# First attention of a two-layer fp32 model: the order of the query and key transposes, the scores and the weighted sums on TensorE and ScalarE

### Which function is being tuned?

```python
q, k, v = l2norm(q), l2norm(k), l2norm(v)
sim  = einsum('bhid,bhjd->bhij', q, k)
attn = square(relu(1.0 - r * (1.0 - sim)))
aggr = einsum('bhij,bhjd->bhid', attn, v)
out  = tanh_norm(aggr) * tanh(silu(gates)) * exp(ls_hws)
```

### What does the change do?

In step 5 both engines place tile 7's scores (on ScalarE, their relu) between the second and the third group of transposes. In step 7 the first two groups of half 1 stand ahead of the last weighted sum; behind it come the next head's scores of tile 0, the third group, and the scores of tile 1. The scores of tile 0 now wait for the read of the second group; the wait for the third group's read is at tile 4 of the next turn. The matmuls, transposes and copies are the same in number and size.

```diff
-        def transposes_qk(n, half, base):
+        def transposes_qk(n, half, base, fs=(0, 1, 2)):
             pe.wait_ge(s_qks, 2 * n + half + 1)
-            for f in range(3):
+            for f in fs:
                 pe.wait_ge(s_free, base + f + 1)
...
         def similar(n, e, j):
             pe.wait_ge(s_aff, NT * n + j + 1)
+            if j == HALF and not (isinstance(n, int) and n == 0):
+                pe.wait_ge(s_free, fill_base(n, True) + 2)
...
                 if after and j == 5:
-                    transposes_qk(n + 1, 0, qk_base)
+                    transposes_qk(n + 1, 0, qk_base, (0, 1))
                 if j < NT - 2:
                     similar(n, e, j + 2)
+                if after and j == 5:
+                    transposes_qk(n + 1, 0, qk_base, (2,))
                 if after and j == NT - 1:
-                    transposes_qk(n + 1, 1, qk_base + 3)
-                    pe.wait_ge(s_free, qk_base + 6 + 2)
-                    similar(n + 1, 1 - e, 0)
+                    transposes_qk(n + 1, 1, qk_base + 3, (0, 1))
                 aggregate(n, e, j)
             if after:
+                pe.wait_ge(s_free, qk_base + 5 + 2)
+                similar(n + 1, 1 - e, 0)
+                transposes_qk(n + 1, 1, qk_base + 3, (2,))
                 similar(n + 1, 1 - e, 1)
...
-        def read_qk(e, half, base):
+        def read_qk(e, half, base, fs=(0, 1, 2)):
...
-            for f, dst in enumerate((q_hl[e], q_lh[e], k_hl)):
+            for f in fs:
+                dst = (q_hl[e], q_lh[e], k_hl)[f]
...
                 if after and j == 5:
-                    read_qk(1 - e, 0, qk_base)
-                    gate_tanh(1 - e)
+                    read_qk(1 - e, 0, qk_base, (0, 1))
                 if j < NT - 2:
                     affinity(n, e, j + 2)
+                if after and j == 5:
+                    read_qk(1 - e, 0, qk_base, (2,))
+                    gate_tanh(1 - e)
                 if after and j == NT - 1:
-                    read_qk(1 - e, 1, qk_base + 3)
+                    read_qk(1 - e, 1, qk_base + 3, (0, 1))
                     affinity(n + 1, 1 - e, 0)
+                    read_qk(1 - e, 1, qk_base + 3, (2,))
                     gate_final(n + 1, 1 - e)
```

### What does the profiler show before the change?

One profiled execution on the slowest core, in us unless ns is written; L12 is line 12 of the kernel. 1 busy time (PEld: TensorE's weight loads), 2 busy tenths in 40 slices (PEclk: granted clock), 3 DMA queues, 4 the chain that ended last, 5 costly groups with the idle time before them and its releaser, 6 DMA issues. The chain is left out here.

```text
span 3392.4 us, 51644 instructions
## 1 busy us (share of the span) xinstructions
PE 3090.1 (91%) x18400; PEld 2499.2 (74%) x18400; DVE 2136.1 (63%) x5227; ACT 1588.5 (47%) x2551; POOL 144.6 (4%) x166
## 2 busy tenths in 40 slices
PE   5999999998998999979969999999899979998798
PEld 4999999987786444458769999999877764443687
DVE  4677777675765677552647667777757647774525
ACT  3555555552222466632335555555532325666322
POOL 0000000030000111010000000000300000000100
PEclk9999999999999699989979999999999987899899
DMA  1000000011421000022200000000114200000321
GB/s 53 20 19 19 18 11 18 19 57 47 104 80 36 1 1 1 1 91 66 89 27 20 19 19 19 19 19 19 47 56 109 80 22 1 1 1 1 100 66 53
DMA packets 119020, 122.63 MB, mean 36 GB/s; under 512 B 24640, under 2 KB 82752, under 8 KB 118848
## 3 DMA queue, kind: packets, MB, share of 16 engines
q1 hardware_dynamic: 118848, 120.39, 12.0%
HBM read 103.59 MB, written 16.78 MB: 35 GB/s over the span
## 5 line engine op out<-in xcount | busy, mean ns | idle before, releaser
L677 PE MATMUL heads0b_fill<-heads0b_w,xT_hi 128*128 128x384 f32 x1024 | 265.7, 340 | 14.7 <-DVE heads0b_w L904 14.7
L677 PE MATMUL heads0a_fill<-heads0a_w,xT_hi 128*128 128x384 f32 x1024 | 266.3, 341 | 6.4 <-DVE heads0a_w L904 6.4
L714 PEld LDWEIGHTS heads0b_agg_ps<-heads0b_vn,heads0b_attn 128*128 128x128 f32 x2048 | 246.0, 192 | 14.8 <-DVE heads0b_attn L947 3.9
L714 PEld LDWEIGHTS heads0a_agg_ps<-heads0a_vn,heads0a_attn 128*128 128x128 f32 x2048 | 245.5, 192 | 15.0 <-DVE heads0a_attn L947 4.1
L714 PE MATMUL heads0b_agg_ps<-heads0b_vn,heads0b_attn 128*128 128x128 f32 x2048 | 247.4, 275 | 4.3 <-DVE heads0b_attn L947 3.1
L714 PE MATMUL heads0a_agg_ps<-heads0a_vn,heads0a_attn 128*128 128x128 f32 x2048 | 247.0, 275 | 4.3 <-DVE heads0a_attn L947 3.1
L947 DVE TENSOR_TENSOR heads0a_attn<-heads0a_aff 128x1024 f32<-128x1024 f32 x128 | 161.0, 1259 | 124.0 <-PE heads0a_agg_ps L714 72.4
L947 DVE TENSOR_TENSOR heads0b_attn<-heads0b_aff 128x1024 f32<-128x1024 f32 x128 | 159.4, 1246 | 126.4 <-PE heads0b_agg_ps L714 75.4
L1686 ACT ACTIVATE heads1a_ex<-heads1a_p 128x512 f32<-128x512 f32 (+3 forms) x384 | 167.8, 493 | 77.7 <-PE heads1a_p L1621 75.7
L1686 ACT ACTIVATE heads1b_ex<-heads1b_p 128x512 f32<-128x512 f32 (+3 forms) x384 | 167.7, 493 | 74.6 <-PE heads1b_p L1621 72.8
L677 PEld LDWEIGHTS heads0b_fill<-heads0b_w,xT_hi 128*128 128x128 f32 x1024 | 184.3, 189 | 16.3 <-DVE heads0b_w L904 14.9
(11 more groups left out here) (518 smaller groups left out, 7019.2 us busy)
## 6 DMA issues: line engine op xcount, KB each, us to landing
heads0a_w_raw<-in_Wkv SPq DMA_DIRECT2D x15, 384.0 KB, 4.2
heads0b_w_raw<-in_Wkv SPq DMA_DIRECT2D x15, 384.0 KB, 4.0
gu0a_raw_gu<-in_gu_words SPq DMA_DIRECT2D x11, 512.0 KB, 4.7
gu0b_raw_gu<-in_gu_words SPq DMA_DIRECT2D x11, 512.0 KB, 4.7
out0a_wo_raw<-in_Wo SPq DMA_DIRECT2D x16, 256.0 KB, 4.4
out0b_wo_raw<-in_Wo SPq DMA_DIRECT2D x16, 256.0 KB, 3.7
heads0a_w_raw<-in_Wqg SPq DMA_DIRECT2D x15, 256.0 KB, 3.6
heads0b_w_raw<-in_Wqg SPq DMA_DIRECT2D x15, 256.0 KB, 3.4
```

Source lines behind the costliest of these rows:

```text
L677: mm = pe.matmul(out, xT[x][:, k, j * P:(j + 1) * P], w[y][:, k, :], start=(k == 0 and (x, y) == PAIRS[0]), stop=(k == KD - 1 and (x, y) = ...
L714: mm = pe.matmul(agg_ps[:, t, :], attn[j % 2][:, t * P:(t + 1) * P], vn[e][:, j, :], start=(j == 0 and t % HALF == 0), stop=(j == NT - 1), ...
```

### What were the times without the change?

| what | before |
|---|---|
| measured time, median of 3 | 3388.19 us |
| the profiled execution's own time | 3394.21 us |
| its span in the trace | 3392.4 us |
| TensorE matmul busy | 3090.1 us, 91% |
| VectorE busy | 2136.1 us, 63% |
| ScalarE busy | 1588.5 us, 47% |
| stretch 120 to 170 us (first attention): TensorE, VectorE, ScalarE busy | 48.24, 35.16, 26.82 of 50 us |
| granted TensorE clock, 120 to 720 us | 1.00 of full speed |
| granted TensorE clock, 770 to 820 us | 0.89 of full speed |

### What was expected?

TensorE was taken to bound the first attention. Removed waits of 53 us, less 11 for VectorE's square, plus small pipeline gains, less 3 for matmul switches, made about 42 us faster: 3345 us, range 3332 to 3364.

### Faster or slower?

The kernel now needs 1.2% less time.

The kernel takes 3345.76 us after the change (median of 4 runs, 3336.77 to 3361.64) against 3387.56 us before (4 runs, 3384.97 to 3388.84): 41.8 us less, a ratio of 0.9878 (95% interval 0.9853 to 0.9904). The profiled execution took 3345.72 us, in a span of 3344.0 us.

The account below looks back on a forecast made before the run.

Parts of the forecast that it names:

- What bounds the stage: First attention: TensorE bounds it, busy 96% of it at full clock; most of its remaining idle time is three waits per turn.
- three waits per turn: First attention: third transposes wait for the first group's copy, twice; next head's first scores for the keys' copy; 1.76 us.
- the first wait: Step 5, third group of transposes waiting for the first group's copy: 0.65 us, to be filled by about 1 us of scores.
- the other two: Step 7, third transposes and next head's first scores: 0.34 and 0.77 us, to be filled by nearly 3 us of work.
- What comes back: Step 7: last weighted sum waits some 0.3 to 0.4 us for VectorE's square of tile 7, 9 to 12 us in 30 turns.
- VectorE's price: Step 7: the loss from waiting for VectorE's square of tile 7, entered as 11 us in the forecast sum.
- the gain itself: First attention: all three waits go, 1.76 us per turn, 53 us over 30 turns.
- small unpriced gains: First attention: small gains in refilling TensorE's pipeline, given no separate size in the forecast sum.
- More switches between kinds of matmul: First attention, TensorE: two more changes between kinds of matmul per turn, under 0.1 us each, 3 us in all.
- The other side: Both first attentions: clock falls to mean 0.95, losing about 70 us, near 3416 us; slower by over 0.2% had chance 0.04.

### Why was the prediction right?

The main cause is that TensorE no longer stands idle while ScalarE copies the transposed queries and keys out of PSUM: the first attention's two stretches took 1376.3 us before and 1328.4 us after, 47.9 us less, at nearly the same TensorE busy time (1301.1 and 1298.7 us) and the same granted clock of 0.99.

**What bounds the stage.** It was said that TensorE bounds the first attention and that three waits per turn, each for a copy out of PSUM, are most of its idle time. Over some 13 turns, 22.1 us of such waits became none, and TensorE's idle time in the two stretches fell from 75.3 to 29.8 us.

**Each wait is filled by work that stood behind it.** It was said that scores fill the first wait, and the last weighted sum and the next head's scores the other two. With step 5's reordering alone the stretches became 18.4 us shorter, with step 7's alone 39.9 us. Within step 7 the place of the next head's first scores counts most: with the last weighted sum moved as in the change, but these scores again behind the third group of transposes and behind the copy of the keys, 27.0 us came back, 0.93 us per turn. So here an interleaving helped only where independent matmuls stood between the last transposes and the first instruction that waits for their copy. Whether the looser semaphore wait would do it without the new order is not shown.

**What comes back.** It was said that the last weighted sum would catch up with VectorE's square of tile 7 and wait 0.3 to 0.4 us per turn, 9 to 12 us in all. It does: it starts 1.06 us behind the start of the eight transposes ahead of it, and 0.71 us behind them where only step 7 is reordered, so it loses 0.35 us per turn. This loss needs both reorderings; it is most of why they gain 18.4 and 39.9 us alone, 58.3, and 47.9 together. A second loss was not named. The half-1 transposes wait for VectorE's last copy, which now ends 0.12 us before they start: they start 3.69 us behind the start of the two weighted sums ahead of them, and 3.56 us where VectorE's run is shorter, 0.13 us lost. Step 5's reordering has this loss by itself (3.70 us). That VectorE causes both is shown by leaving three of its instructions, about 0.6 us, out of the run that leads to this square: that made the changed kernel 16.5 us faster, 0.55 us per turn, and gained nothing without the change, where a turn took 43.66 us with and without it. VectorE's price was therefore 16.5 us, where 11 had been set.

**The size.** 42 us were forecast and 41.8 measured, which is in part luck. The interval of the measured ratio allows 32.5 to 49.8 us, the two traces differ by 48.4, and a steady turn gained 1.76 us where the forecast comes to 1.4. The term that was too small is the gain itself. The removable waits were taken as the idle time ahead of the waiting instructions, 0.65 + 0.34 + 0.77 = 1.76 us per turn, with small unpriced gains of about 3 us in 30 turns beside them. From the start of each group of transposes to the start of what follows it, the four groups took 1.52 + 0.37 + 1.22 + 1.31 = 4.42 us in a turn before. Where nothing holds them up, in the changed kernel with the shorter VectorE run, eight take 0.71 and four 0.29 us, 2.00 in all: 2.42 us less. The idle time leaves out the end of the matmul ahead, which the next one overlaps when it does not have to wait: eight transposes are recorded as 0.87 us long, and the next matmul starts 0.71 us behind their start. Against it stood two costs. More switches between kinds of matmul had been put at 3 us; in that kernel the weighted sums behind transposes take 0.07 us longer from start to start (3.56 in place of 3.49 us for two, 1.78 in place of 1.71 for one), 0.14 us per turn or 4 us in 30, about as forecast. VectorE took 0.55. That makes 2.42 - 0.14 - 0.55 = 1.73 us against the 1.76 measured. So a gain and a loss that were both set too small cancelled in part; the rest is that the first and last turns of a batch gained less than the steady ones, and the scatter of the medians.

**The other side.** The forecast of a slower kernel rested on a lower granted clock once the idle time is gone. The clock in both stretches was 0.99 before and after, and 0.99 in each of the five other kernels, so this did not come.

### What carries over to other kernels?

Where two engines pass a PSUM buffer to and fro, look for the waits of the bounding engine and put matmuls that need nothing from the copy between the last write and the first use of what is copied; move the semaphore wait to the first true use as well, since without new order and looser wait at the keys' copy 27.0 us of the 47.9 were gone. Price a wait from start to start, against the same instructions where they do not wait: here 2.42 us per turn, where the idle time in front of the waiting instructions was 1.76. Before adding up such gains, look at how early the other inputs arrive: VectorE's copy came 0.8 us early, the first reordering alone used that up, and with both an engine that was busy 72% of the time set the pace twice in a turn.

### What did the runs show of the hardware?

**The scatter goes with the granted clock.** Runs of one kernel differ by up to 0.9% here. Of 19 runs of the kernel before on one chip, the fastest, 3381.01 us, had a mean granted clock of 0.952 over the whole run, and the slowest, 3411.75 us, one of 0.940. The traces show one place where the clock differs. The second attention, which the change does not touch, took in the trace after the change

```profile
1081.10:1423.50 342.40, 315.75 (x2124) 154.68 (x2128) 223.32 (x716) 212.52 (x476) 26.09 (x44) 0.86 0.00 1
2742.80:3085.50 342.70, 315.60 (x2124) 154.60 (x2128) 223.33 (x716) 212.55 (x475) 26.09 (x44) 0.86 0.00 1
```

and in the kernel with the shorter VectorE run

```profile
1070.90:1426.10 355.20, 329.67 (x2124) 158.58 (x2128) 223.72 (x716) 213.22 (x476) 26.14 (x44) 0.81 0.00 1
2736.00:3084.80 348.80, 323.43 (x2124) 156.05 (x2128) 223.69 (x716) 213.21 (x475) 26.12 (x44) 0.83 0.00 1
```

The instruction counts of TensorE are the same, and 12.8 us go with a mean granted clock of 0.81 of full in place of 0.86, a mix of time at 2.4 and at 1.2 GHz. That is more than the 10.4 us by which the two reorderings fail to add up, and it is why the stretches and the steady turns, not the medians, carry the verdicts here. In the trace after the change the clock is low at the start of that stage. These are the first transposes of the stage, with the idle time ahead of them, and three stretches:

```profile
1075.15 0.75 PE L1593 MATMUL heads1a_fill<-ident_r,heads1a_ka 128*128 128x128 f32 x4 [11.44 <-POOL heads1a_ka L1740]
```

```profile
1066.00:1081.00 15.00, 2.92 (x16) 2.26 (x16) 2.93 (x14) 2.35 (x4) 7.32 (x13) 0.50 0.00 1
1081.10:1144.00 62.90, 57.78 (x228) 30.41 (x228) 44.04 (x145) 24.54 (x48) 4.79 (x8) 0.50 0.00 1
1146.00:1200.00 54.00, 50.31 (x407) 24.41 (x403) 39.54 (x129) 37.43 (x87) 4.48 (x8) 1.00 0.01 1
```

TensorE had been granted full clock up to the end of the stage before, at 1063.7 us. In the 11.44 us for which it then stood idle the clock fell to 0.50 of full, 1.2 GHz. From 1081 us on TensorE was busy 92% of 62.9 us by the records and stayed at 0.50; from 1146 us on, 93% busy, it had 2.4 GHz. The Trainium skill, "TensorE: Matmul & The Clock Gate", section "What's actually happening", says that the low rate is the default state and that activity lifts it. The trace agrees on the fall, which followed idleness; why 92% busy by the records left the clock low for so long is not explained by that sentence, and no run here shows it.
